# Six transformer layers on eight cores: the layer norm's shift goes into the bias of the first feed-forward product, and all stages are ordered anew

**Profiler page.** One profiled execution on the slowest core, in us unless ns is written; L12 is line 12 of the kernel. 1 busy time (PEld: TensorE's weight loads), 2 busy tenths in 40 slices (PEclk: granted clock), 3 DMA queues, 4 the chain that ended last, 5 costly groups with the idle time before them and its releaser, 6 DMA issues.

```text
span 285.9 us, 11579 instructions; the slowest of 8 cores (278.5 to 285.9 us)
## 1 busy us (share of the span) xinstructions
PE 249.3 (87%) x4993; PEld 151.7 (53%) x4993; DVE 199.6 (70%) x440; ACT 187.1 (65%) x380; POOL 145.1 (51%) x127
## 2 busy tenths in 40 slices
PE   6758897998859999978998899998899899989894
PEld 2535442256745466454473665736467574646673
DVE  0588635899634985956958878687786869659823
ACT  1464532785738759748767677877669777795285
POOL 4240140899935670791934929169190734647100
PEclk9995568999978999999999999999899999999999
DMA  5999000000800022060022600326003200220000
GB/s 149 337 264 286 13 0 3 1 2 5 213 13 2 2 76 67 16 222 5 3 76 79 218 9 3 85 70 221 6 4 106 50 3 6 76 76 2 5 5 14
DMA packets 14097, 19.97 MB, mean 70 GB/s; under 512 B 1696, under 2 KB 10464, under 8 KB 13920
## 3 DMA queue, kind: packets, MB, share of 16 engines
q1 hardware_dynamic: 13760, 19.07, 22.2%
q10 hardware_dynamic: 288, 0.17, 0.2%
HBM read 19.14 MB, written 0.10 MB: 67 GB/s over the span
## 4 chain that ended last, share of the span: by engine, by line
PE 59%; DVE 17%; ACT 13%; issue 6%; DMA 2%; POOL 2%; ACTq 0%; DVEq 0%
PE ps L798 16%; PE ps L816 6%; PE ps L872 6%; PE ps L890 6%; PE ps L926 5%; PE ps L746 4%; PE ps L844 3%; DVE xmax L1227 3%; PE ps L721 2%; ACT L1160 2%; DMA in_a<-pack_a 2%; PE ps L948 2%; DVE by_sin L1343 2%; ACT raw L1110 2%; ACT raw L1065 2%
## 5 line engine op out<-in xcount | busy, mean ns | idle before, releaser
L609 POOL TENSOR_TENSOR by_cos<-raw,rot_cos 128x512 f32<-128x512 f32 x41 | 52.1, 1281 | 53.3 <-ACT raw L1065 53.2
L798 PE MATMUL ps<-w_qkv,xs 128*32 128x512 f32 (+1 forms) x656 | 67.5, 523 | 4.9 <-ACT xs L1129 1.3
L618 POOL TENSOR_TENSOR by_sin<-by_sin,by_cos 128x512 f32<-128x512 f32 x41 | 51.7, 1277 | 0.6
L1065 ACT COPY raw<-ps 128x512 f32<-128x512 f32 x41 | 23.9, 583 | 18.9 <-PE ps L798 18.7
L798 PEld LDWEIGHTS ps<-w_qkv,xs 128*32 128x32 f32 x656 | 17.8, 112 | 33.2 <-issue 15.9
L1343 DVE TENSOR_TENSOR by_sin<-ps,rot_sin 128x512 f32<-128x512 f32 x41 | 27.9, 684 | 8.8 <-ACT raw L1065 8.3
L624 POOL TENSOR_TENSOR raw<-raw,rinv_high 128x384 f32<-128x384 f32 (+2 forms) x13 | 10.8, 831 | 44.0 <-DVE ps L1377 44.0
L1104 ACT COPY qkT<-ps 128x512 f32<-128x512 f32 x41 | 23.5, 583 | 12.2 <-PE ps L816 11.8
L1352 DVE SCALAR_TENSOR_TENSOR by_sin<-ps,by_sin 128x512 f32<-128x512 f32 x41 | 27.2, 688 | 4.6 <-ACT ps L1094 2.3
L1331 DVE TENSOR_REDUCE ps<-squares 128x8 f32<-128x512 f32 x41 | 26.4, 680 | 0.2 <-ACT squares L1085 0.2
L816 PE MATMUL ps<-in_a,by_sin 128*128 128x128 f32 x164 | 24.8, 283 | 1.8 <-DVE by_sin L1352 0.6
(11 more groups left out here) (131 smaller groups left out, 418.1 us busy)
## 6 DMA issues: line engine op xcount, KB each, us to landing
w_qkv<-Wqkv SPq DMA_DIRECT2D x18, 512.0 KB, 6.1
w_o<-Wo SPq DMA_DIRECT2D x6, 512.0 KB, 4.4
in_c<-pack_c SPq DMA_DIRECT2D x1, 2048.0 KB, 14.4
w<-W SPq DMA_DIRECT2D x6, 341.0 KB, 3.6
w<-W SPq DMA_DIRECT2D x6, 192.0 KB, 3.8
in_w<-pack_w SPq DMA_DIRECT2D x1, 384.0 KB, 8.7
in_a<-pack_a SPq DMA_DIRECT2D x1, 320.0 KB, 6.2
in_w<-pack_w SPq DMA_DIRECT2D x1, 256.0 KB, 8.1
```

The lines of the kernel that those rows point to most:

```text
L609: nc.gpsimd.tensor_tensor(by_cos[:, slot].rearrange("p (k h d) -> p k h d", k=2, d=HDIM), raw[:, slot].rearrange("p (k h d) -> p k h d", k ...
L618: nc.gpsimd.tensor_tensor(by_sin[:, slot], by_sin[:, slot], by_cos[:, slot], ALU.add).then_inc(rot_done.sem, 1)
L798: mm = nc.tensor.matmul(ps[WIN * q:WIN * q + WIN, FILL[n % 2], width * i:width * i + width], xs[:, WIN * slot:WIN * slot + WIN], weights[: ...
L1065: nc.scalar.copy(raw[:, FILLED[at][part], :], ps[:, bank, :]).then_inc(raw_copied.sem, 1)
```

**Timings so far.**

| | us |
|---|---|
| time before, median of 2 runs | 285.92 (285.9 to 285.94) |
| the profiled execution's own time | 287.97 |
| its span on the slowest core (core 7) | 285.9 |
| spans of the 8 cores | 278.5 to 285.9 |
| TensorE busy (matmuls) | 249.3 (87%) |
| VectorE busy | 199.6 (70%) |
| ScalarE busy | 187.1 (65%) |
| GpSimd busy | 145.1 (51%) |
| chain of waits: TensorE, VectorE, ScalarE, issue | 59%, 17%, 13%, 6% |

**Computes.**

```
x = x + tanh(g_xattn) * cross_attention(layernorm(x), ctx)          # 4 x 256 x 128, 16 heads
x = x + tanh(g_ffn) * stack(layernorm(x))
# stack: 6 layers, each one
x = attn_layer(shift_tokens(x), Wqkv, q_scale, k_scale, Wo) + x      # 16 heads of 64, windows of 32 tokens
x = ffn_layer(shift_tokens(x), g, bln, W1, b1, W2, b2) + x

def ffn_layer(x, g, bln, W1, b1, W2, b2):
    mu = x.mean(-1, keepdims=True)
    var = ((x - mu) ** 2).mean(-1, keepdims=True)
    xn = (x - mu) / jnp.sqrt(var + 1e-05) * g + bln
    hg = xn @ W1 + b1                                                # 128 -> 2 * 341
    a, gate = jnp.split(hg, 2, -1)
    return a * gelu(gate) @ W2 + b2
```

**Patch.**

`normalise` loses its second instruction: one scalar_tensor_tensor multiplies the centred x by the gain column and the inverse deviation. The shift column `bln` is multiplied with W1 once a layer: in the first group of each layer six one-column matmuls follow the variance's matmul, and two adds of VectorE behind `ffn_in` put the product and b1 into `bias`, which gelu and `inner` read from then on. The up matmuls of that group and all gelus wait for it. Beside this STARTS, WHEN, ZEROS and SPACERS have new values for all 13 groups, so every engine's order can differ (the values of WHEN are left out below).

```diff
-ZEROS = {("fill", (0, 0), 1): 1, ("fill", (0, 1), 1): 2, ("fill", (0, 1), 2): 2, ("fill", (0, 1), 3): 2,
-         ("fill", (1, 1), 2): 6, ("fill", (1, 1), 7): 1, ("fill", (1, 2), 3): 5, ("fill", (1, 2), 4): 1,
-         ("fill", (2, 1), 2): 1, ("fill", (2, 2), 3): 1, ("fill", (3, 1), 0): 5, ("fill", (3, 1), 4): 1,
-         ("fill", (3, 2), 0): 4, ("fill", (3, 2), 3): 2, ("fill", (4, 1), 0): 1, ("fill", (4, 2), 0): 3,
-         ("fill", (5, 1), 0): 5, ("turn_qk", (3, 1), 1): 1, ("turn_qk", (3, 2), 1): 1, ("turn_qk", (4, 2), 0): 1,
-         ("turn_qk", (4, 2), 2): 1, ("turn_qk", (5, 2), 0): 1, ("turn_qk", (5, 2), 1): 2, ("turn_qk", (5, 2), 2): 6,
-         ("scores", (5, 1), 0): 2, ("values", (1, 1), 0): 1, ("values", (1, 2), 0): 2, ("values", (2, 2), 0): 1,
-         ("values", (4, 2), 0): 2, ("values", (5, 1), 0): 6, ("centre", (0, 0), 0): 1, ("centre", (3, 1), 0): 1,
-         ("variance", (0, 0), 0): 1, ("variance", (1, 1), 0): 1, ("variance", (2, 1), 0): 2, ("down", (0, 1), 0): 2,
-         ("down", (1, 2), 0): 1, ("down", (5, 1), 0): 2}
-SPACERS = dict(zip(SEQUENCE, [31, 12, 14, 0, 0, 19, 14, 21, 23, 13, 3, 5, 0]))
+ZEROS = {("fill", (0, 0), 0): 1, ("fill", (0, 0), 1): 1, ("fill", (0, 1), 3): 1, ("fill", (0, 2), 0): 2,
+         ("fill", (0, 2), 4): 2, ("fill", (1, 1), 2): 3, ("fill", (1, 1), 5): 2, ("fill", (1, 1), 7): 2,
+         ("fill", (1, 2), 0): 3, ("fill", (1, 2), 4): 1, ("fill", (2, 1), 0): 2, ("fill", (2, 1), 4): 4,
+         ("fill", (2, 2), 0): 5, ("fill", (3, 1), 0): 8, ("fill", (3, 2), 0): 2, ("fill", (3, 2), 1): 2,
+         ("fill", (3, 2), 3): 2, ("fill", (3, 2), 4): 1, ("fill", (4, 1), 0): 3, ("fill", (4, 2), 0): 8,
+         ("fill", (4, 2), 4): 1, ("fill", (5, 2), 3): 1, ("turn_qk", (2, 1), 2): 3, ("turn_qk", (2, 2), 2): 1,
+         ("turn_qk", (4, 1), 0): 1, ("turn_qk", (5, 2), 1): 4, ("scores", (5, 1), 0): 2, ("values", (1, 1), 0): 1,
+         ("values", (1, 2), 0): 1, ("values", (3, 2), 0): 1, ("values", (5, 1), 0): 5, ("centre", (0, 2), 0): 2,
+         ("centre", (1, 2), 0): 3, ("centre", (3, 1), 0): 2, ("variance", (0, 1), 0): 3, ("variance", (0, 2), 0): 1,
+         ("variance", (1, 1), 0): 1, ("variance", (5, 1), 0): 1, ("variance", (5, 2), 0): 1, ("down", (4, 1), 0): 2,
+         ("down", (5, 2), 0): 1}
+SPACERS = dict(zip(SEQUENCE, [0, 0, 34, 3, 23, 0, 1, 34, 5, 7, 3, 0, 0]))
...
-STARTS = {(0, 0): 0.2, (0, 1): 2.675, (0, 2): 10.265, (1, 1): 32.354, (1, 2): 58.398, (2, 1): 75.758, (2, 2): 94.073,
-          (3, 1): 111.894, (3, 2): 127.979, (4, 1): 144.381, (4, 2): 160.588, (5, 1): 176.825, (5, 2): 190.272}
+STARTS = {(0, 0): 0.216, (0, 1): 2.691, (0, 2): 8.114, (1, 1): 31.282, (1, 2): 59.448, (2, 1): 76.87, (2, 2): 96.466,
+          (3, 1): 113.224, (3, 2): 129.49, (4, 1): 145.98, (4, 2): 162.753, (5, 1): 179.203, (5, 2): 192.027}
...
         centred2 = sb("centred2", [P, 2, P])
         log_var = sb("log_var", [P, 2, P])
         rstd = sb("rstd", [P, 2, P])
-        normed = sb("normed", [P, 2, P])
+        bias = sb("bias", [P, 2, 2 * NCH])
         ffn_in = sb("ffn_in", [P, 2, P])
         gelu = sb("gelu", [P, 2, NCH, P])
         hidden = gelu
...
 
         T_Y, T_X1, T_VAR = 0, P, 2 * P
         T_NORM2, T_INV, T_RINV = 400, 440, 496
+        T_BIAS = 384
 
         a_loaded, b_loaded, c_loaded, m_loaded = sem("a_loaded"), sem("b_loaded"), sem("c_loaded"), sem("m_loaded")
         w_q_loaded, w_x_loaded, mask_built = sem("w_q_loaded"), sem("w_x_loaded"), sem("mask_built")
...
         x1c_mm, squared_x1, var_mm = signal("x1c_mm", "centre"), signal("squared_x1", "square_x1"), signal("var_mm", "variance")
         means_set = sem("means_set")
         log_var_done, rstd_done = signal("log_var_done", "deviation"), signal("rstd_done", "deviation")
-        normed_done, ffnin_done = signal("normed_done", "normalise"), signal("ffnin_done", "normalise")
+        ffnin_done = signal("ffnin_done", "normalise")
+        bias_mm, bias_done = sem("bias_mm"), sem("bias_done")
         gate_mm, up_mm = signal("gate_mm", "gate"), signal("up_mm", "up")
         gelu_done, hid_done, down_mm = signal("gelu_done", "gelus"), signal("hid_done", "inner"), signal("down_mm", "down")
         fin_mm, fin_done, stored = sem("fin_mm"), sem("fin_done"), sem("stored")
...
         def wait_layer(engine, signal, layer):
 
             engine.wait_ge(signal.sem, max(signal.after((layer, g)) for g in range(3) if ASKED.get((layer, g))))
+
+        def first_of_layer(at):
+            return at[1] == min(g for layer, g in FILLED if layer == at[0])
 
         def tile_cols(t):
             return slice(P * t, P * t + P)
...
                 wait(pe, squared_x1, at)
                 nc.tensor.matmul(ps[:, ATT[SET[at]][0], T_VAR:T_VAR + n], mean[:], centred2[:, SET[at], 0:n], start=True, stop=True)\
                     .then_inc(var_mm.sem, 1)
+                if first_of_layer(at):
+                    pe.wait_ge(lcol_loaded[at[0] % 2], 16 * (at[0] // 2 + 1))
+                    pe.wait_ge(w1_loaded, 16 * (at[0] + 1))
+                    for i in range(2 * NCH):
+                        f0, fs = CHUNKS[i % NCH]
+                        f = FFN * (i // NCH) + f0
+                        mm = nc.tensor.matmul(ps[0:fs, ATT[SET[at]][1], T_BIAS + i:T_BIAS + i + 1], w_1[:, f:f + fs],
+                                              column(at[0], LN_B), start=True, stop=True)
+                    mm.then_inc(bias_mm, 1)
 
             def gate_or_up(at, up):
 
...
                 if not up:
                     zeros("gate", at, 0, ATT[SET[at]][1])
                 wait(pe, ffnin_done, at)
+                if up and first_of_layer(at):
+                    pe.wait_ge(bias_done, 2 * (at[0] + 1))
                 pe.wait_ge(w1_loaded, 16 * (at[0] + 1))
                 for j, (f0, fs) in enumerate(CHUNKS):
                     f = f0 if up else FFN + f0
...
 
                 n, fs = tokens(at)[1], CHUNKS[j][1]
                 wait(act, gate_mm, at)
+                act.wait_ge(bias_done, 2 * (at[0] + 1))
                 nc.scalar.activation(gelu[0:fs, SET[at], j, 0:n], ps[0:fs, ATT[SET[at]][0], P * j:P * j + n], ACT.Gelu,
-                                     bias=column(at[0], B_FGATE + j)[0:fs]).then_inc(gelu_done.sem, 1)
+                                     bias=bias[0:fs, at[0] % 2, NCH + j:NCH + j + 1]).then_inc(gelu_done.sem, 1)
 
             def load_exp(at, _):
                 nc.scalar.preload_act_table_set("natural_log_exp_and_others")
...
 
             def normalise(at, _):
 
-                n, s, bank = tokens(at)[1], SET[at], ATT[SET[at]][0]
+                layer, n, s, bank = at[0], tokens(at)[1], SET[at], ATT[SET[at]][0]
+                dve.wait_ge(lcol_loaded[layer % 2], 16 * (layer // 2 + 1))
                 wait(dve, rstd_done, at)
-                nc.vector.tensor_tensor(normed[:, s, 0:n], ps[:, bank, T_X1:T_X1 + n], rstd[:, s, 0:n], ALU.mult)\
-                    .then_inc(normed_done.sem, 1)
-                dve.wait_ge(lcol_loaded[at[0] % 2], 16 * (at[0] // 2 + 1))
-                wait(dve, normed_done, at)
-                nc.vector.tensor_scalar(ffn_in[:, s, 0:n], normed[:, s, 0:n], column(at[0], LN_G), column(at[0], LN_B),
-                                        ALU.mult, ALU.add).then_inc(ffnin_done.sem, 1)
+                nc.vector.scalar_tensor_tensor(ffn_in[:, s, 0:n], ps[:, bank, T_X1:T_X1 + n], column(layer, LN_G), rstd[:, s, 0:n],
+                                               ALU.mult, ALU.mult).then_inc(ffnin_done.sem, 1)
+                if first_of_layer(at):
+                    dve.wait_ge(bias_mm, layer + 1)
+                    chunks = lambda tile: tile.rearrange("p (w j) -> p w j", j=NCH)
+                    shift_in, given = chunks(ps[:, ATT[s][1], T_BIAS:T_BIAS + 2 * NCH]), chunks(lcol[:, layer % 2, B_UP:B_UP + 2 * NCH])
+                    total, rest = chunks(bias[:, layer % 2, :]), CHUNKS[-1][1]
+                    nc.vector.tensor_tensor(total[:, :, 0:NCH - 1], shift_in[:, :, 0:NCH - 1], given[:, :, 0:NCH - 1], ALU.add)\
+                        .then_inc(bias_done, 1)
+                    nc.vector.tensor_tensor(total[0:rest, :, NCH - 1:NCH], shift_in[0:rest, :, NCH - 1:NCH], given[0:rest, :, NCH - 1:NCH],
+                                            ALU.add).then_inc(bias_done, 1)
 
             def inner(at, j):
 
                 n, s, fs = tokens(at)[1], SET[at], CHUNKS[j][1]
                 if j == 0:
+                    dve.wait_ge(bias_done, 2 * (at[0] + 1))
                     wait(dve, up_mm, at)
                 wait(dve, gelu_done, at, j)
                 nc.vector.scalar_tensor_tensor(hidden[0:fs, s, j, 0:n], ps[0:fs, ATT[s][1], P * j:P * j + n],
-                                               column(at[0], B_UP + j)[0:fs], gelu[0:fs, s, j, 0:n], ALU.add, ALU.mult)\
+                                               bias[0:fs, at[0] % 2, j:j + 1], gelu[0:fs, s, j, 0:n], ALU.add, ALU.mult)\
                     .then_inc(hid_done.sem, 1)
 
```

(142 more changed lines are left out.)

16 lines of the change are left out of this document (removed), and 35 rows, old and new, of the table WHEN.

**Forecast.** TensorE was taken to bound the layers, busy 87% of the span. Removal and additions nearly cancelled, -3.5 against +3.5 us, and the order gave 1 us of gain: 285.0 us, about no change, range 280.5 to 289.5.

**Outcome.** Change in run time: +5.1%.

| | before | after |
|---|---|---|
| time, median, us | 287.39 (285.9 to 290.05, 10 runs) | 301.89 (298.64 to 315.95, 11 runs) |
| ratio to before | | 1.0511, 95% interval 1.0463 to 1.0559 |
| profiled execution, us | 287.97 | 301.76 |
| its span on the slowest core, us | 285.9 (core 7) | 299.9 (core 1) |
| granted clock of the 8 cores | 0.922 to 0.951 | 0.903 to 0.915 |

The change costs 5.1%. In some executions the cores of one die are granted a lower clock than the others; ratios leave those executions out, medians in us do not, and the sums per core further down are of cores 4 to 7, which were undisturbed in every profile. The page of the changed kernel: busy time by engine, clock by slice, chain of waits by engine, and the groups that answer to the earlier trace rows.

A forecast was written before the change was run, and what follows sets the result against it.

The forecast's parts named there:

- What it adds: Six one-column bias matmuls once a layer on TensorE: 6.4 us in six layers, 2 to 3 us of it real cost.
- What remains is the order: New order of all stages: more evenly placed zeros may avoid a clock dip or open another; 1 us of gain.
- removed and added work cancel: Whole kernel: removal and additions nearly cancel, -3.5 against +3.5 us.
- one dip of the clock more or less: Fill matmuls near 200 us: 16 took 3.65 us where 24 took 1.86 at 226 us; 2.4 us lost by that measure.
- What the change removes: One VectorE instruction in each of 13 layer norm groups: 2.5 us on the second half's chain, perhaps 1 us more in the first.
- 12 more zero matmuls: Zero matmuls rise from 81 to 93 behind the start: up to 4.6 us busy, mostly in waits, say 1 us.
- The other side: Bias matmuls fully on the path (6.4 us), another clock dip (2.4 us), 3.5 us saved: about 291 us; slower by over 2%, chance 0.10.

**Why the prediction was wrong.**

The prediction was 285.0 us, no change, with 280.5 to 289.5; the ratio came out at 1.0511, 301.89 us.

**The main cause** is in no term of its sum. TensorE's code comes in pieces of 16 KB, about one per 256 instructions, and TensorE can stop while it waits for the next one. In the changed kernel two of these fetches fall inside the 1.5 MB loads of w_qkv at about 165 and 205 us, in the middle of the scores' matmuls. All eight cores stop there, for 1.4 to 4.5 us each time, and nearly all run the next 3.4 to 10.2 us at half clock. Over all profiles, every one of 266 idle stretches of 0.9 us or more that no other engine explains ends 1.0 to 1.8 us after such a piece has landed. With the w_qkv loads of layers 2 to 5 made tiny, and nothing else changed, the changed kernel took 290.77 us, ratio 1.0149, and the same edit brought the kernel before to 283.76 us, ratio 0.9872: of the 14.5 us between them 7.0 are left, so about half of the loss went with the loads. And with TensorE's code shifted by some 120 instructions ahead of all layers, and nothing changed in the layers, the changed kernel took 325.99 us. So where the fetches fall in the code is worth more time than the work that the change adds. The other half, 7 us, has other causes; they follow under "What it adds".

**The step that failed: "What remains is the order", with 1 us of gain.** The prediction let removed and added work cancel and put the new order at 1 us of gain. The order was taken for a matter of clock dips that zeros even out, and code fetches were in no term. What the runs showed in its place: the order and the added instructions together decide what each fetch falls into. The changed instructions with the old tables took 306.15 us, the old instructions with the new tables 310.87 us, both worse than the two versions whose tables belong to their instructions. The kernel before had signs of it. It needed 3.65 us for 16 fill matmuls at 204 us, and this was read as bad luck of the clock; but at about 195 to 203 us seven of its eight cores stop by "issue" for 0.5 to 1.5 us behind a fetch, and its slowest core stops for 3.45 us at 78 us.

**Clock.** The prediction allowed for one dip of the clock more or less, at 2.4 us. From 60 us on, the time in which TensorE was busy at half clock rose from 9.8 to 25.9 us a core (mean of cores 4 to 7), so at most (25.9 - 9.8) / 2 = 8 us of work were lost to it. The Trainium skill, "TensorE: Matmul & The Clock Gate", Part 1, gives this clock a state of 4/8 at 1.2 GHz and one of 8/8 at 2.4 GHz; the trace agrees, with 0.50 granted in the 6.8 us behind the first stop of the changed kernel's slowest core and 1.00 before it.

**What the change removes.** Foretold: 0.329 us a group replaced by a fused one of 0.26 us, and the outliers on the chain, 2.5 us and perhaps 1 more. The instruction takes 0.318 us at the median, its longest is 0.351 us against 1.456 before. So the outliers went and the fused one is a little dearer than foretold. The time that TensorE stood idle for other engines fell from 14.6 to 9.1 us a core. That 3.5 us came back is not shown by a run of its own.

**What it adds.** Foretold: 6.4 us of bias matmuls, of which 2 to 3 real. They take 6.7 us, and the chain of waits runs through all six blocks. That the total came near is luck: the sum had 36 weight loads of 0.179 us one behind the other, while the trace has 72 loads of 0.192 us (two for each matmul) that overlap and pass every 0.093 us (1.12 us / 12). With every weight load cut to a small part of its bytes (w_o, w_1 and w_2 from layer 1 on, w_qkv from layer 2 on) the changed kernel took 291.18 us and the one before 283.97 us, and neither has a stop of 0.9 us at a fetch: 7.2 us are left for bias matmuls, 12 more zero matmuls (0.420 us mean), clock and order together, less the waits saved. By place they divide so: as a mean of all eight cores the changed kernel is 2.1 us behind at the end of layer 4 and 7.2 us behind at the end of layer 5, so 5.1 us arise in the last layer. The first five layers, with five of the six bias blocks, cost 2.1 us net; how much of that is bias matmuls, zeros or saved waits is open.

In the last layer of the changed kernel ScalarE's table load (L1178) stands ahead of the x (L1146) that TensorE waits 2.12 us for, and the last matmuls run at half clock. The chain after and, second, before:

```profile
292.12 1.28 ACT L1178
...
293.42 0.34 ACT xs L1146
...
294.01 0.58 PE ps L752
294.59 0.51 PE ps L960 x2
295.10 1.18 PE ps L965 x12
```

```profile
280.07 0.34 ACT xs L1129
...
281.04 0.33 DVE gelu L1423
...
281.41 0.85 PE ps L948 x12
```

This wait is the order's doing, and the runs show it: on all eight cores of the six kernels with the new tables, whether the normalise was old or new, it lasts 2.12 to 2.29 us, and in the five kernels with the old tables no wait for this x in the last layer is over 0.33 us. The half clock in the last layer is the other part, 5.4 us against 0.4 a core with the cut loads, which at half speed is up to 2.5 us. Together they come near the 5.1 us; what lowers the clock there, some of it ahead of the wait, is open.

**The other side.** It was priced at about 291 us, with all bias matmuls on the path and one dip more. That is what the kernel takes once the loads are tiny (290.77 us). The agreement is at least in part chance: of the 7 us that are then left, 5.1 us arise in the last layer, in part by a wait for x that the price did not hold, and the first five layers with five of the six bias blocks cost 2.1 us net. The 11 us above it are the fetches that meet the loads, which were not in the price.

**What to carry to other kernels.**

In a kernel of thousands of unrolled small matmuls, any added or removed instruction moves all later code fetches. So an "issue" idle (a wait for nothing that the profile names) inside a run without semaphores is to be looked up beside the packets of the instruction queue, in all cores, before work or order is blamed. Changes of such a kernel should be compared with the weight loads cut away and with the code shifted by a part of a fetch as well; one timing alone measures the edit and an alignment together, and here 120 instructions at the very start were worth 24 us. Here tables that were tuned for one stream of instructions did not carry over to another: either crossing was slower than both versions.
